# A layer of state-space mixer and feed-forward on eight cores: weights cast ahead in DRAM, banks evacuated one by one, scan steps staggered

## What was changed

Six things are changed together.

1. `w2t` and `wot` are cast to bf16 by DMA from DRAM to DRAM, into `w2bf_s` and `wobf_s`, a contiguous row for each partition. The 32 casts are issued on GpSimd's queue during the two passes over `x`. Stages four and five read these copies, alternately from SyncE's and ScalarE's queues; the activations `a_s` and `yg_s` are read over both queues too.
2. The loads of `x` and the stores of `r_s` alternate between SyncE's and ScalarE's queues.
3. In the in-projection ScalarE copies banks 0 and 1 out of PSUM, VectorE evacuates banks 2 and 3 with the product as before, and then multiplies the copied half in SBUF.
4. In `ph3_unit` the loop over token blocks is outside, two PSUM banks alternate, and each is evacuated as soon as its 16 matmuls are done.
5. A chunk's transposes wait for the quarter of the load that they read, not for all of it.
6. The group steps of the scan are staggered: step i forms the exponentials of group i and the products of group i-1, over more PSUM banks; a chunk has nine such steps.

```diff
+    def precast_piece(n=1):
...
+                src = w2t[:, m * 128:(m + 1) * 128].rearrange("(k p) c -> p k c", p=128)
+                dst = w2bf_s[m].rearrange("p (k c) -> p k c", c=128)
...
+            pc_state[kind].append(gG.issue("gpsimd", dst, src))
...
         for k in range(NK):
-            if k >= 2:
-                p.w("sync", "vE", xcons[k - 2])
-            sv = gS.issue("sync", xstage[k % 2][:, :], xT[k * 128:(k + 1) * 128, :])
+            precast_piece(1)
+            if k % 2 == 0:
...
+                sv = gS.issue("sync", xstage[k % 2][:, :], xT[k * 128:(k + 1) * 128, :])
+            else:
...
+                sv = gSc.issue("scalar", xstage[k % 2][:, :], xT[k * 128:(k + 1) * 128, :])
...
+                def s_ev(e):
+                    e.activation(cslab[:, 3:3 + 512], pb[0][:, :], AF.Copy)
+                    return e.activation(cslab[:, 3 + 512:3 + 1024], pb[1][:, :], AF.Copy)
+                sevac[m] = p.o("scalar", s_ev, "sE")
...
-                    for tb in range(4):
+                    for tb in (2, 3):
...
+                p.w("vector", "sE", sevac[m])
+                vevac.append(p.o("vector", lambda e: e.tensor_tensor(
+                    cslab[:, 3:3 + 1024], cslab[:, 3:3 + 1024], rmsf_b[:, 0:1024], OP.mult), "vE"))
...
         def ph3_unit(m):
...
-                for k in range(NK):
-                    for tb in range(4):
-                        last = e.matmul(pb[tb][:, :],
+            for tb in range(4):
+                idx = m * 4 + tb
+                if idx >= 2:
+                    p.w("tensor", "vE", st3["qfv"][idx - 2])
+                def t_mm(e, m=m, tb=tb, idx=idx):
+                    for k in range(NK):
+                        last = e.matmul(pb[idx % 2][:, :],
                                         w1b[m % 2][:, k * 128:(k + 1) * 128],
                                         xn[k][:, tb * 512:(tb + 1) * 512],
                                         start=(k == 0), stop=(k == NK - 1))
...
+                    if bi < 5:
+                        p.w("tensor", "sE", silv[bmap[bi]])
...
-                for g in range(8):
+                for i in range(9):
+                    mcb_prev = st4["mcb01"]
+                    if i < 8:
...
+                        p.w("tensor", "sE", st4["lex01"])
+                        tl0 = p.o("tensor", lambda e, f=t_lm: f(e, q=0, bank=4), "tE")
+                        tl1 = p.o("tensor", lambda e, f=t_lm: f(e, q=1, bank=7), "tE")
...
+                        def s_lex(e):
+                            e.activation(lexp[:, :], pb[4][:, 0:512], AF.Exp)
+                            return e.activation(eas[:, :], pb[7][:, 0:512], AF.Exp)
...
+                    if i >= 1:
+                        g2 = i - 1
...
+                        st4["ydq"] = p.o("tensor", t_yd, "tE")
...
             for m in range(NK):
+                eng5 = "sync" if m % 2 == 0 else "scalar"
...
-                w2sem.append(gG.issue("gpsimd", dst_ap, src_ap))
+                w2sem.append((gS if m % 2 == 0 else gSc).issue(
+                    eng5, w2slab[m % 2][:, :], w2bf_s[m][:, :]))
```

More of the change, by code:

```diff
@@ L126, in build @@
     out1_s = nc.dram_tensor("out1_s", [NK, 128, L], F32, kind="Internal").ap()
+    w2bf_s = nc.dram_tensor("w2bf_s", [NK, 128, 64 * 128], BF16, kind="Internal").ap()
+    wobf_s = nc.dram_tensor("wobf_s", [NK, 128, 32 * 128], BF16, kind="Internal").ap()
     dbg = {}
@@ L246, in build @@
     gD = DGroup(p, "dD")
+    gSc = DGroup(p, "dC")
+    gRc = DGroup(p, "dT2")
+    pc_jobs = [("w2", m) for m in range(NK)] + [("wo", m) for m in range(NK)]
+    pc_state = {"i": 0, "w2": [], "wo": []}
+    def precast_piece(n=1):
+        for _ in range(n):
+            if pc_state["i"] >= len(pc_jobs):
+                return
+            kind, m = pc_jobs[pc_state["i"]]
+            pc_state["i"] += 1
+            if kind == "w2":
+                src = w2t[:, m * 128:(m + 1) * 128].rearrange(
+                    "(k p) c -> p k c", p=128)
+                dst = w2bf_s[m].rearrange("p (k c) -> p k c", c=128)
+            else:
+                src = wot[:, m * 128:(m + 1) * 128].rearrange(
+                    "(k p) c -> p k c", p=128)
+                dst = wobf_s[m].rearrange("p (k c) -> p k c", c=128)
+            pc_state[kind].append(gG.issue("gpsimd", dst, src))
     if n_phases >= 1:
@@ L262, in build @@
         gS.issue("sync", dtw_sb[0:64, :], dtwt)
+        precast_piece(2)
         def g_consts_a(e):
@@ L314, in build @@
         p.w("tensor", "gE")
+        sc_cnt = []
         for k in range(NK):
-            if k >= 2:
-                p.w("sync", "sE", p.cnt["sE"] - 1)
-            sv = gS.issue("sync", xstage[k % 2][:, :], xT[k * 128:(k + 1) * 128, :])
+            precast_piece(1)
+            if k % 2 == 0:
+                if k >= 2:
+                    p.w("sync", "sE", sc_cnt[k - 2])
+                sv = gS.issue("sync", xstage[k % 2][:, :],
+                              xT[k * 128:(k + 1) * 128, :])
+            else:
+                if k >= 2:
+                    p.w("scalar", "sE", sc_cnt[k - 2])
+                sv = gSc.issue("scalar", xstage[k % 2][:, :],
+                               xT[k * 128:(k + 1) * 128, :])
             p.w("scalar", *sv)
@@ L397, in build @@
         for k in range(NK):
-            if k >= 2:
-                p.w("sync", "vE", xcons[k - 2])
-            sv = gS.issue("sync", xstage[k % 2][:, :], xT[k * 128:(k + 1) * 128, :])
+            precast_piece(1)
+            if k % 2 == 0:
+                if k >= 2:
+                    p.w("sync", "vE", xcons[k - 2])
+                sv = gS.issue("sync", xstage[k % 2][:, :],
+                              xT[k * 128:(k + 1) * 128, :])
+            else:
+                if k >= 2:
+                    p.w("scalar", "vE", xcons[k - 2])
+                sv = gSc.issue("scalar", xstage[k % 2][:, :],
+                               xT[k * 128:(k + 1) * 128, :])
             p.w("vector", *sv)
@@ L433, in build @@
                                     rstage[k % 2][:, :]))
-            prs.append(gR.issue("sync", r_s[k], rstage[k % 2][:, :]))
+            if k % 2 == 0:
+                p.w("sync", "vE")
+                prs.append(gR.issue("sync", r_s[k], rstage[k % 2][:, :]))
+            else:
+                p.w("scalar", "vE")
+                prs.append(gRc.issue("scalar", r_s[k], rstage[k % 2][:, :]))
             rsems.append(prs)
         gR.waitall("sync")
+        gRc.waitall("scalar")
         gD.waitall("sync")
@@ L470, in build @@
         wsem, vfold, tmm, vevac = [], [], [], []
+        sevac = {}
         statc = {}
@@ L506, in build @@
                 p.w("tensor", "vE", vevac[m - 1])
+                if m - 1 in sevac:
+                    p.w("tensor", "sE", sevac[m - 1])
             def t_mm(e, m=m, w=w):
@@ L532, in build @@
             if m < 48:
+                p.w("scalar", "tE", tmm[m])
+                p.w("scalar", "vE", p.cnt["vE"])
+                def s_ev(e):
+                    e.activation(cslab[:, 3:3 + 512], pb[0][:, :], AF.Copy)
+                    return e.activation(cslab[:, 3 + 512:3 + 1024], pb[1][:, :],
+                                        AF.Copy)
+                sevac[m] = p.o("scalar", s_ev, "sE")
                 def v_ev(e, m=m):
                     last = None
-                    for tb in range(4):
+                    for tb in (2, 3):
                         last = e.tensor_tensor(
@@ L539, in v_ev @@
                     return last
-                vevac.append(p.o("vector", v_ev, "vE"))
+                p.o("vector", v_ev, "vE")
+                p.w("vector", "sE", sevac[m])
+                vevac.append(p.o("vector", lambda e: e.tensor_tensor(
+                    cslab[:, 3:3 + 1024], cslab[:, 3:3 + 1024],
+                    rmsf_b[:, 0:1024], OP.mult), "vE"))
                 p.w("vector", "vE")
@@ L587, in build, with s_evg @@
                         p.w("vector", *pr)
+                p.w("scalar", "tE", tmm[m])
+                p.w("scalar", "vE", p.cnt["vE"])
+                if mg >= 1:
+                    p.w("scalar", "sE", gsil[mg - 1])
+                def s_evg(e):
+                    e.activation(gtmp[:, 0:512], pb[0][:, :], AF.Copy)
+                    return e.activation(gtmp[:, 512:1024], pb[1][:, :], AF.Copy)
+                sevac[m] = p.o("scalar", s_evg, "sE")
                 def v_evg(e):
                     last = None
-                    for tb in range(4):
+                    for tb in (2, 3):
                         last = e.tensor_tensor(
@@ L595, in v_evg @@
                     return last
-                vevac.append(p.o("vector", v_evg, "vE"))
+                p.o("vector", v_evg, "vE")
+                p.w("vector", "sE", sevac[m])
+                vevac.append(p.o("vector", lambda e: e.tensor_tensor(
+                    gtmp[:, 0:1024], gtmp[:, 0:1024],
+                    rmsf_b[:, 0:1024], OP.mult), "vE"))
```

(183 more changed lines are left out.)

155 lines of the change are left out of this document (19 added, 136 removed).

## The computation

```python
xn = layernorm(x)
out = x + mamba2(xn) + ffn(xn)

# ffn: 2048 -> 8192 -> 2048
h = xn @ W1.T
a = gelu(clip(round(h / 0.1), -32768, 32767) * 0.1)
ffn = a @ W2.T

# mamba2: d_inner 4096, 64 heads of 64, state 128, 8 groups
proj = rmsnorm(xn) @ in_proj_w.T              # 2048 -> 10304
X, A_dt, B, C, gate = split(proj)
conv = silu(rmsnorm(causal_conv4(X, B, C)))   # 6144 channels, 4 taps
dt = softplus(A_dt @ dt_w.T + dt_b);  A = -exp(A_log) * dt
Y = chunked_scan(X, A, B, C)                  # per chunk and head: L * (C B^T) X + carry
mamba2 = xn + (rmsnorm(Y) * silu(gate)) @ out_proj_w.T
```

## Where the time went without the edit

| what | value |
|---|---|
| timed runs, us | 7291.73 and 7596.0 |
| the profiled execution's own time, us | 7285.45 |
| its span, slowest core, us | 7283.9 |
| spans of the eight cores, us | 7215.6 to 7283.9 |
| TensorE matmul busy | 4552.5 us, 63% |
| VectorE busy | 2454.0 us, 34% |
| ScalarE busy | 1053.3 us, 14% |
| software DMA queue (GpSimd's) | 627728 packets, 159.66 MB, 23.7% of 16 engines |
| hardware DMA queues | 299488 packets, 302.20 MB, 14.6% of 16 engines |

### Its profile

How to read it: one execution, slowest core, us unless ns; L and a number is a source line. 1 busy time by engine, 2 the same in 40 slices (tenths; PEclk the granted TensorE clock), 3 DMA queues, 4 the chain that set the end, 5 groups by cost and what they waited for, 6 DMA issues and landing times.

```text
span 7283.9 us, 60049 instructions; the slowest of 8 cores (7215.6 to 7283.9 us)
## 1 busy us (share of the span) xinstructions
PE 4552.5 (63%) x22744; PEld 2189.2 (30%) x22744; DVE 2454.0 (34%) x3493; ACT 1053.3 (14%) x1563; POOL 283.2 (4%) x215
## 2 busy tenths in 40 slices
PE   3048889888454554545455554545547976984888
PEld 0013333333232332323232232322313432431333
DVE  2557777221433433333334333334410000000111
ACT  3001111111222222222212222222200000000000
POOL 0000000000000000000000000000000100000000
PEclk7569999999666666666666666666678998996877
DMA  3344443443212112121211212121149988978453
GB/s 93 121 92 64 64 64 62 65 59 57 49 24 52 21 26 52 24 52 24 52 24 24 52 24 52 27 49 26 21 94 123 107 127 119 107 95 137 74 87 70
DMA packets 927500, 465.70 MB, mean 64 GB/s; under 512 B 790000, under 2 KB 871920, under 8 KB 919024
## 3 DMA queue, kind: packets, MB, share of 16 engines
q0 software_dynamic: 627728, 159.66, 23.7%
q1 hardware_dynamic: 299488, 302.20, 14.6%
HBM read 478.86 MB, written 142.61 MB: 85 GB/s over the span
## 4 chain that ended last, share of the span: by engine, by line
PE 58%; DVE 19%; ACT 9%; issue 5%; DMA 4%; another core or an unknown queue 2%; SPq 2%; DVEq 1%; ACTq 0%; POOLq 0%
PE pb L512 16%; PE pb L705 13%; PE pb L1196 12%; PE pb L1256 7%; DVE arena L719 2%; DMA arena<-xT 2%; DVE arena L722 2%; ACT arena L731 2%; SPq L84 2%; DVE arena L536 2%; DVE arena L725 2%; PE pb L960 1%; PE pb L955 1%; DVE arena L1007 1%
## 5 line engine op out<-in xcount | busy, mean ns | idle before, releaser
L512 PE MATMUL pb<-arena 128*128 128x512 bf16 (+1 forms) x5184 | 1148.3, 383 | 183.9 <-DVE arena L592 91.8
L1196 PE MATMUL pb<-arena 128*128 128x512 bf16 x4096 | 898.9, 382 | 244.8 <-DMA arena<-w2t 195.6
L705 PE MATMUL pb<-arena 128*128 128x512 bf16 x4096 | 991.7, 407 | 50.8 <-DVE arena L725 42.8
L512 PEld LDWEIGHTS pb<-arena 128*128 128x128 bf16 (+1 forms) x5184 | 506.2, 99 | 827.8 <-issue 245.5
L1256 PE MATMUL pb<-arena 128*128 128x512 bf16 x2048 | 542.8, 437 | 188.5 <-DMA arena<-yg_s 108.4
L1196 PEld LDWEIGHTS pb<-arena 128*128 128x128 bf16 x4096 | 400.7, 98 | 743.0 <-issue 272.7
L705 PEld LDWEIGHTS pb<-arena 128*128 128x128 bf16 x4096 | 426.5, 104 | 614.7 <-issue 200.6
L996 PE MATMUL pb<-arena 128*128 128x64 bf16 x1024 | 99.3, 237 | 726.9 <-DVE arena L979 549.0
L719 DVE TENSOR_SCALAR arena<-pb 128x512 f32<-128x512 f32 x256 | 177.1, 692 | 1058.0 <-PE pb L935 563.0
L1212 DVE TENSOR_TENSOR arena<-pb,arena 128x512 f32<-128x512 f32 x64 | 41.2, 686 | 1094.3 <-PE pb L1196 1094.3
L1256 PEld LDWEIGHTS pb<-arena 128*128 128x128 bf16 x2048 | 222.2, 109 | 509.1 <-issue 449.7
(11 more groups left out here) (146 smaller groups left out, 4421.2 us busy)
## 6 DMA issues: line engine op xcount, KB each, us to landing
arena<-w2t POOLq DMA_DIRECT2D x32, 2048.0 KB, 28.1
arena<-w_in POOLq DMA_DIRECT2D x80, 512.0 KB, 6.4
arena<-xT SPq DMA_DIRECT2D x32, 1024.0 KB, 6.7
arena<-w1t POOLq DMA_DIRECT2D x64, 512.0 KB, 7.7
a_s<-arena SPq DMA_DIRECT2D x64, 512.0 KB, 2.6
arena<-a_s SPq DMA_DIRECT2D x2, 16384.0 KB, 72.9
craw_s<-arena SPq DMA_DIRECT2D x48, 512.0 KB, 2.6
arena<-craw_s SPq DMA_DIRECT2D x32, 768.0 KB, 9.3
```

Source lines behind the costliest of these rows:

```text
L512: last = e.matmul(pb[tb][0:w, :], wf[m % 2][:, k * w:(k + 1) * w], xn[k][:, tb * 512:(tb + 1) * 512], start=(k == 0), stop=(k == NK - 1))
L705: last = e.matmul(pb[tb][:, :], w1b[m % 2][:, k * 128:(k + 1) * 128], xn[k][:, tb * 512:(tb + 1) * 512], start=(k == 0), stop=(k == NK - 1))
L1196: last = e.matmul(pb[2 * (m % 2) + tb][:, :], w2slab[m % 2][:, k * 128:(k + 1) * 128], atile[k][:, tb * 512:(tb + 1) * 512], start=(k == 0 ...
```

## Measured

Run time went down by 7.9%.

The kernel after takes 6684 to 6752 us where the kernel before takes 7284 to 7301 us: a ratio of 0.921, with a 95% interval of 0.917 to 0.926. The forecast was 6700 us, with 6350 to 7020 us as its range. The profiled execution after took 6705.3 us, with a span of 6703.7 us.

The account below looks back on a forecast made before the run. Three parts were taken to reach the path that sets the end, the interleaved first product and scan being the largest: 7290 - 870 (that stage) + 340 (casts) - 60 (w2 stage) = 6700 us, between 6350 and 7020.

Parts of the forecast that it names:

- The evacuation: Interleaved first product and scan: banks evacuated during the next bank's matmuls, near 3 us exposed; 8 us less in 64 rounds, 510 us.
- The stagger: Scan steps no longer wait for own exponentials and carry-out: 2.7 us less in 128 steps, 350 us, less 16 drain steps of 4 us.
- Transposes that wait for a quarter of the load: Interleaved stage: transposes starting on the first quarter of a load give perhaps 70 us more.
- The casts of w2 and wo ahead of the first projection weight: Before the in-projection: casts in GpSimd's queue take some 700 to 800 us; projection starts near 800 instead of 460, 340 us later.
- The second product: w2 stage, already busy for 521 of 650 us: contiguous bf16 weights save about 60 us, mostly at the two block starts.
- The evacuation shared with ScalarE in the in-projection: In-projection: evacuation stays as long, two banks and then a product of 1024 columns; gain nothing.

## Looking back

### Why the prediction was right in its sum and wrong in two terms

The kernel became faster, 6705 us in the profiled run against a forecast of 6700 us, because of the stage that interleaves the first feed-forward product with the scan: it fell from 3608 to 2515 us. Two parts did it, and each was run by itself. Evacuating bank by bank, put alone into the kernel before, took that stage on one core from 3588 to 3019 us and the kernel to 6684 to 6702 us, as fast as all six parts together. With the old scan steps put back into the kernel after, the stage took 490 us more on that core and the kernel some 500 us more.

A round, below, is one block of the first product with the three scan steps that follow it.

- **The evacuation was said to hide behind the matmuls but for its last quarter, 510 us in 64 rounds.** Right in its mechanism, and a little small: the stage became 569 us shorter, 8.9 us a round. The last quarter was put near 3 us and the trace after has 2.5 us. The evacuation held up more than the next scan step: on that core the transposes at a chunk's start waited 378 us for VectorE before and 294 us with the banks alone, and those of its closing norm waited 297 and 252 us for ScalarE. (A matmul block was put at 14 us; the one in the trace before takes 16.6 us. This enters no term.)
- **The stagger was said to save 2.7 us in each of 128 steps less 64 us of drain, near 290 us.** Right in its mechanism, mis-sized: it measured 490 us. The forecast took 9.4 us for every step, which is the first step of a round; the second took 10.6 us. It set a step after at 6 to 7 us, bound by eight VectorE operations of up to 0.69 us. The trace after shows 5.4 us between two steps: the eight operations follow each other almost without gaps, and the two mask products, which now read a bf16 copy of the group's product in SBUF instead of PSUM, take 0.43 us each instead of 0.69 us. And it counted all three steps of a round alike, though the last one's VectorE work now runs under the next matmul block, which starts 1.4 us after that step's first operation, where it started 7.5 us after it before.
- **Transposes that wait for a quarter of the load were given 70 us.** No run isolated them. Two runs that differ in them and in nothing else of this stage lie 35 us apart there, and the waits ahead of the transposes fell by 38 us.
- **The casts of w2 and wo ahead of the first projection weight were to delay the projection from 460 to 800 us.** It started at 805 us. That the projection waits for the casts in GpSimd's queue was right: the last cast was issued at 758.5 us, and TensorE stood 254 us in wait for its first weight. The size came out by luck. The forecast added up landing times, 28.1 and 21.0 us a load or 786 us in all, and took them for the rate. But after the passes over x the casts of wo followed each other every 10.9 us; at that rate the 48 MB of all casts would be about 520 us, by estimate. That DRAM writes are at least as dear as SBUF writes was assumed; for each MB these casts took about what the casting loads of the second product took of the DMA engines (10.9 against 11.4 us). The forecast gave nothing for the transfers of x, which kept the same DMA engines busy: beside them the casts of w2 followed each other every 39 us, and the passes ended at about 551 us instead of 349 us. The price was larger than the 336 us seen: with the casts left out the projection started at 353.7 us, so they cost 452 us there and hid the 115 us that the second queue for x had gained. The Trainium skill's page "DMA: Bandwidth & Descriptors", section "SWDGE vs HWDGE vs iDMA", says that a DMA that casts has to be issued from GpSimd. In this trace all casts are in GpSimd's queue, the one that the projection's weights use; no run shows whether another engine could issue them.
- **The second product was to become 60 us shorter with contiguous bf16 weights.** This step failed: it became 175 us longer. The forecast looked at how long a load takes (10 to 13 us after, 28.1 us before) and not at when it is issued. Before, the weights had GpSimd's queue to themselves and a load was issued as soon as the block before last had freed its buffer, a whole block ahead; after, every other load stood on SyncE's queue behind the store of the block before, and TensorE waited 15.4 us for each of 14 of them. With all these loads on ScalarE's queue the stage took 1109 us, 49 us less than before, and the kernel 6453 us. The Trainium skill's page "DMA: Bandwidth & Descriptors", section "Issuing engines are not separate DMA queues", says that issuing on several engines saves only the time of issuing. In this stage the trace shows no saving: the split cost 224 us through the order on one of the two engines. In the second pass over x the order of a queue worked the other way. In the kernel before, each load of x (6.7 us) was issued behind the store of the slice before it, after VectorE's 9.6 us of work on that slice, and VectorE waited 113 us for x in that pass. In the run without casts, whose passes differ from the kernel before in the two queues alone, it waited 6 us, which is most of the 115 us gained there.
- **The evacuation shared with ScalarE in the in-projection was to change nothing.** The stage took 1430 us against 1418 us.

So the sum was met by luck: two errors of opposite sign, 224 us too little gain in one stage and 235 us too little cost in another. More than half of what the other parts gained was spent on the casts: without them the kernel takes 6038 to 6088 us.

### What to carry to other kernels

A load is worth what its place in the issuing queue lets it be: before moving a prefetch to another engine, read which instruction stands in front of it there and what that one waits for. Work that is done ahead to relieve a later stage is paid where its queue is needed next; price it there, and look whether the later stage was waiting for it at all. A landing time is not a rate: here the casts of wo landed 34.1 us after their issue, and one was issued every 10.9 us. Where two dependent pieces of work alternate on in-order engines, count for each piece what still blocks the engine that sets the pace, not the length of the piece.

### What was not expected of the hardware

Casting from DRAM to DRAM was about as dear as casting into SBUF. After the passes over x, with no other transfer at work, 12 casts of a wo slab (1 MB written) were issued from 627.8 to 758.5 us, one every 10.9 us. In the second product of the kernel before, the casting loads wrote 64 MB into SBUF and took 62.9% of the time of the 16 DMA engines in 1158 us, which is 11.4 us for each MB (counted in this way, by the time of the packets, the casts of wo took 12.8 us). While the casts ran beside the passes over x, a load of x took 13.3 to 15.6 us to land, where it took 5.2 to 6.4 us on the same two queues without the casts.

The granted clock of the interleaved stage followed the idle time: 0.66 before, 0.69 with the banks alone, 0.75 with both parts.
